# Sums of the up projection chained on VectorE, out of PSUM, with new instruction orders

### What is the reference?

```python
def xattn(q, k, v):
    scaled = einsum('bsd,bse->bde', q, k) / sqrt(512)
    return einsum('bde,bse->bsd', softmax(scaled, axis=1), v)

def ffn(x):
    gate_up = einsum('bsh,oh->bso', x, w_gu)   # w_gu = fp4 value * scale of its group of 128
    gate, up = gate_up[..., :I], gate_up[..., I:]
    y = einsum('bsi,hi->bsh', silu(gate) * up, w_down)
    return y / sqrt(mean(y * y, axis=-1) + 1e-6)

x = x + xattn(layernorm(x), ctx, ctx)
x = x + ffn(layernorm(x))
```

### Which lines change?

For gate all stays as it was: four scaled sums in two parts, one add on GpSimd. For up ScalarE scales only n = 4, and VectorE takes n = 5, 6 and 7 one after the other, each added to the running part as it is read from PSUM. The last of them writes up itself, into `gate_up` in even tiles and into the free half of `part_b` in odd ones, so there is no add on GpSimd for up. VectorE has five sums of a tile in place of four, ScalarE three in place of four. The instruction orders of TensorE, VectorE, ScalarE and GpSimd are new throughout, for the first macro, for the macros in steady state and for the last.

```diff
+        def by_scalar(n):
+            return n < 2 * G - 2 and n % 2 == 0
+        EVENS, ODDS = G - 1, G + 1
+        def up_of(m, t):
+            return gate_up[:, 1, :] if (m * T + t) % 2 == 0 else part_b[:, 1, :]
+        def scaled_count(m, t, n):
+            if by_scalar(n):
+                return (m * T + t) * EVENS + n // 2 + 1
+            return (m * T + t) * ODDS + (n // 2 + 1 if n < 2 * G - 2 else n - G + 2)
...
             def group_sum(m, t, n):
...
-                    if released % 2 == 0:
-                        pe.wait_ge(even_scaled, released // 2 + 1)
-                    else:
-                        pe.wait_ge(odd_scaled, (released + 1) // 2)
+                    before = (released // GROUP_SUMS, released % GROUP_SUMS // (2 * G), released % (2 * G))
+                    pe.wait_ge(even_scaled if by_scalar(before[2]) else odd_scaled, scaled_count(*before))
...
             def scale_odd(m, t, n):
...
-                part = (part_a if g == 1 else part_b)[:, k, :]
-                nc.vector.scalar_tensor_tensor(out=part, in0=sum_bank(m, t, n)[:, :], scalar=gu_scale[:, g, k, t:t + 1],
+                if by_scalar(n - 1):
+                    dve.wait_ge(even_scaled, scaled_count(m, t, n - 1))
+                else:
+                    dve.wait_ge(odd_scaled, scaled_count(m, t, n - 1))
+                part = (part_a if k == 1 or g == 1 else part_b)[:, k, :]
+                out = up_of(m, t) if n == 2 * G - 1 else part
+                nc.vector.scalar_tensor_tensor(out=out, in0=sum_bank(m, t, n)[:, :], scalar=gu_scale[:, g, k, t:t + 1],
                                                in1=part, op0=ALU.mult, op1=ALU.add).then_inc(odd_scaled, 1)
...
             def times_up(m, t):
-                dve.wait_ge(gate_up_done, m * (2 * T) + 2 * t + 2)
+                dve.wait_ge(odd_scaled, scaled_count(m, t, 2 * G - 1))
...
-                nc.vector.tensor_tensor(h[:, :], h[:, :], gate_up[:, 1, :], ALU.mult).then_inc(h_done, 1)
+                nc.vector.tensor_tensor(h[:, :], h[:, :], up_of(m, t), ALU.mult).then_inc(h_done, 1)
...
                 scale_odd(m, 10, 5)
-                if ahead:
-                    normalise2(m + 2, 0, 1)
+                scale_odd(m, 10, 6)
+                scale_odd(m, 10, 7)
                 silu(m, 10)
-                scale_odd(m, 10, 7)
...
-            def add_parts(m, t, k):
-                pool.wait_ge(odd_scaled, m * HALF_SUMS + t * G + 2 * k + 2)
...
+            def add_parts(m, t):
+                pool.wait_ge(odd_scaled, scaled_count(m, t, G - 1))
```

More of the change, by code:

```diff
@@ L487, in ffn @@
                 group_sum(m, 0, 0)
-                down(m - 1, 9, 0)
                 group_sum(m, 0, 1)
                 group_sum(m, 0, 2)
+                down(m - 1, 9, 0)
                 down(m - 1, 9, 1)
@@ L518, in ffn @@
                 group_sum(m, 2, 5)
+                down(m, 0, 0)
                 if attend:
@@ L567, in ffn @@
                 if attend:
-                    mix(m + 1, 1, 0, 3)
-                down(m, 2, 3)
+                    mix(m + 1, 1, 1, 0)
+                    mix(m + 1, 1, 1, 1)
+                down(m, 2, 2)
+                if attend:
+                    mix(m + 1, 1, 1, 2)
                 group_sum(m, 5, 5)
@@ L599, in ffn @@
                     scores(m + 2, 0, 1)
-                down(m, 4, 1)
+                down(m, 3, 3)
+                down(m, 4, 0)
                 group_sum(m, 7, 2)
                 group_sum(m, 7, 3)
-                down(m, 4, 2)
+                down(m, 4, 1)
                 if ahead:
@@ L642, in ffn @@
                     mix(m + 2, 0, 0, 1)
+                    mix(m + 2, 0, 0, 2)
+                group_sum(m, 9, 6)
                 group_sum(m, 9, 7)
+                group_sum(m, 10, 0)
                 if ahead:
-                    mix(m + 2, 0, 0, 2)
                     mix(m + 2, 0, 0, 3)
-                group_sum(m, 10, 0)
+                down(m, 6, 3)
                 group_sum(m, 10, 1)
                 group_sum(m, 10, 2)
+                group_sum(m, 10, 3)
                 if ahead:
                     mix(m + 2, 0, 1, 0)
-                group_sum(m, 10, 3)
-                if ahead:
                     mix(m + 2, 0, 1, 1)
@@ L744, in _ @@
             group_sum(0, 3, 1)
+            group_sum(0, 3, 2)
+            group_sum(0, 3, 3)
             down(0, 0, 0)
[L746 to L751, removed]
             group_sum(0, 3, 4)
             group_sum(0, 3, 5)
-            scores(1, 1, 1)
+            down(0, 0, 1)
             group_sum(0, 3, 6)
             group_sum(0, 3, 7)
+            scores(1, 1, 1)
@@ L757, in _ @@
+            down(0, 0, 2)
             group_sum(0, 4, 0)
-            down(0, 1, 0)
+            down(0, 0, 3)
             group_sum(0, 4, 1)
             scores(1, 1, 2)
+            group_sum(0, 4, 2)
+            group_sum(0, 4, 3)
+            down(0, 1, 0)
+            group_sum(0, 4, 4)
+            group_sum(0, 4, 5)
+            scores(1, 1, 3)
             down(0, 1, 1)
             down(0, 1, 2)
-            group_sum(0, 4, 2)
-            group_sum(0, 4, 3)
-            group_sum(0, 4, 4)
@@ L766, in _ @@
-            scores(1, 1, 3)
+            group_sum(0, 4, 6)
+            group_sum(0, 4, 7)
+            group_sum(0, 5, 0)
             down(0, 1, 3)
-            group_sum(0, 4, 5)
-            group_sum(0, 4, 6)
+            turn_ctx(1, 1, 0)
+            group_sum(0, 5, 1)
             down(0, 2, 0)
-            turn_ctx(1, 1, 0)
-            group_sum(0, 4, 7)
+            group_sum(0, 5, 2)
             down(0, 2, 1)
+            turn_ctx(1, 1, 1)
+            group_sum(0, 5, 3)
             down(0, 2, 2)
-            group_sum(0, 5, 0)
@@ L788, in _ @@
             group_sum(0, 6, 0)
-            down(0, 3, 2)
-            mix(1, 1, 0, 1)
+            mix(1, 1, 0, 2)
             group_sum(0, 6, 1)
             group_sum(0, 6, 2)
-            mix(1, 1, 0, 2)
+            group_sum(0, 6, 3)
             mix(1, 1, 0, 3)
-            group_sum(0, 6, 3)
-            down(0, 3, 3)
             group_sum(0, 6, 4)
+            down(0, 3, 2)
             group_sum(0, 6, 5)
             group_sum(0, 6, 6)
+            down(0, 3, 3)
+            group_sum(0, 6, 7)
@@ L800, in _ @@
+            group_sum(0, 7, 0)
             mix(1, 1, 1, 0)
-            down(0, 4, 0)
-            group_sum(0, 6, 7)
             mix(1, 1, 1, 1)
-            group_sum(0, 7, 0)
-            group_sum(0, 7, 1)
             mix(1, 1, 1, 2)
             mix(1, 1, 1, 3)
+            group_sum(0, 7, 1)
             group_sum(0, 7, 2)
+            down(0, 4, 0)
+            scores(2, 0, 0)
             group_sum(0, 7, 3)
+            group_sum(0, 7, 4)
+            group_sum(0, 7, 5)
             down(0, 4, 1)
@@ L811, in _ @@
             down(0, 4, 2)
-            group_sum(0, 7, 4)
-            scores(2, 0, 0)
-            group_sum(0, 7, 5)
+            scores(2, 0, 1)
+            down(0, 4, 3)
             group_sum(0, 7, 6)
-            down(0, 4, 3)
             group_sum(0, 7, 7)
-            scores(2, 0, 1)
+            group_sum(0, 8, 0)
             down(0, 5, 0)
+            scores(2, 0, 2)
+            group_sum(0, 8, 1)
             down(0, 5, 1)
-            group_sum(0, 8, 0)
-            group_sum(0, 8, 1)
@@ L823, in _ @@
             group_sum(0, 8, 2)
-            scores(2, 0, 2)
             group_sum(0, 8, 3)
+            scores(2, 0, 3)
             group_sum(0, 8, 4)
-            down(0, 5, 2)
             group_sum(0, 8, 5)
             group_sum(0, 8, 6)
-            scores(2, 0, 3)
+            down(0, 5, 2)
             down(0, 5, 3)
-            down(0, 6, 0)
             group_sum(0, 8, 7)
             group_sum(0, 9, 0)
+            down(0, 6, 0)
             group_sum(0, 9, 1)
+            group_sum(0, 9, 2)
@@ L836, in _ @@
             turn_ctx(2, 0, 0)
-            group_sum(0, 9, 2)
+            group_sum(0, 9, 3)
+            group_sum(0, 9, 4)
             down(0, 6, 1)
-            group_sum(0, 9, 3)
-            down(0, 6, 2)
-            group_sum(0, 9, 4)
-            turn_ctx(2, 0, 1)
-            down(0, 6, 3)
-            group_sum(0, 9, 5)
-            group_sum(0, 9, 6)
-            down(0, 7, 0)
-            group_sum(0, 9, 7)
+            group_sum(0, 9, 5)
+            turn_ctx(2, 0, 1)
+            group_sum(0, 9, 6)
@@ L848, in _ @@
+            group_sum(0, 9, 7)
+            group_sum(0, 10, 0)
+            down(0, 6, 2)
             mix(2, 0, 0, 0)
@@ L851, in _ @@
             mix(2, 0, 0, 3)
-            down(0, 7, 1)
-            group_sum(0, 10, 0)
+            group_sum(0, 10, 1)
+            down(0, 6, 3)
             mix(2, 0, 1, 0)
+            group_sum(0, 10, 2)
             mix(2, 0, 1, 1)
-            group_sum(0, 10, 1)
-            group_sum(0, 10, 2)
             group_sum(0, 10, 3)
@@ L860, in _ @@
             mix(2, 0, 1, 3)
+            down(0, 7, 0)
+            down(0, 7, 1)
             down(0, 7, 2)
```

(209 more changed lines are left out.)

498 lines of the change are left out of this document (212 added, 286 removed).

### What did one profiled run look like?

The page is one execution under the profiler, slowest core; times in us unless marked ns, Lnnn a source line. Parts: engine busy times, 40 slices in busy tenths (PEclk is TensorE's granted clock), DMA queues, the critical chain, the costliest instruction groups (busy, mean ns, idle before and its releaser), DMA issues.

```text
span 801.4 us, 11360 instructions
## 1 busy us (share of the span) xinstructions
PE 764.9 (95%) x3497; PEld 480.1 (60%) x3497; DVE 605.4 (76%) x989; ACT 529.6 (66%) x1010; POOL 611.6 (76%) x484
## 2 busy tenths in 40 slices
PE   3876999999999999999999999999999999999997
PEld 2653666655666566665666656665666656554554
DVE  5677987788677976879767886779768786767764
ACT  3676775668575875748766685758757486557663
POOL 3768897788767977889777887679778896676565
PEclk9999999999999999999999999999999999999999
DMA  5032011141002210130101410022101201010101
GB/s 160 27 80 52 28 22 58 21 112 53 1 32 75 53 54 27 20 100 22 45 27 23 109 54 0 31 77 52 54 27 20 59 9 46 3 25 4 50 0 54
DMA packets 51334, 35.41 MB, mean 44 GB/s; under 512 B 38462, under 2 KB 38985, under 8 KB 51273
## 3 DMA queue, kind: packets, MB, share of 16 engines
q1 hardware_dynamic: 51273, 34.68, 15.6%
HBM read 17.89 MB, written 8.39 MB: 33 GB/s over the span
## 4 chain that ended last, share of the span: by engine, by line
PE 86%; DVE 5%; ACT 3%; issue 2%; POOL 2%; DMA 1%; SPq 0%; DVEq 0%; ACTq 0%; POOLq 0%
PE psG L429 18%; PE psG L430 17%; PE psD L361 10%; PE psD L359 10%; PE psD L360 10%; PE psA L359 7%; PE psA L361 6%; PE psA L360 6%; PE psA L395 1%; DVE part_a L964 1%; DMA ctx_sb<-in_ctx_dram 1%; DVE h L978 1%; POOL xn_lo L1771 1%; DVE part_b L964 1%; ACT gateupT L1462 1%
## 5 line engine op out<-in xcount | busy, mean ns | idle before, releaser
L1802 POOL TENSOR_TENSOR gate_up<-part_a,part_b 128x512 f32<-128x512 f32 x176 | 245.2, 1393 | 136.0 <-DVE h L972 91.6
L429 PE MATMUL psG<-xT_hi,gateupT 128*128 128x512 f16 x704 | 270.0, 384 | 7.3 <-issue 3.4
L430 PE MATMUL psG<-xT_lo,gateupT 128*128 128x512 f16 x704 | 266.9, 379 | 0.0
L1434 ACT ACTIVATE part_a<-psG,gu_scale 128x512 f32<-128x512 f32 x176 | 120.4, 684 | 97.8 <-PE psG L430 74.2
L359 PE MATMUL psD<-down_hi,h_hi 128*128 128x512 f32 x352 | 177.6, 505 | 0.4 <-POOL h_lo L1807 0.4
L964 DVE SCALAR_TENSOR_TENSOR part_b<-psG,gu_scale,part_b 128x512 f32<-128x512 f32 x176 | 131.2, 746 | 55.3 <-ACT part_b L1434 28.5
L964 DVE SCALAR_TENSOR_TENSOR part_a<-psG,gu_scale,part_a 128x512 f32<-128x512 f32 x176 | 130.9, 744 | 46.8 <-ACT part_a L1434 35.1
L429 PEld LDWEIGHTS psG<-xT_hi,gateupT 128*128 128x128 f16 x704 | 68.2, 97 | 139.6 <-issue 73.1
L1434 ACT ACTIVATE part_b<-psG,gu_scale 128x512 f32<-128x512 f32 x176 | 120.0, 682 | 47.1 <-PE psG L430 46.2
L361 PE MATMUL psD<-down_lo,h_hi 128*128 128x512 f32 x352 | 139.1, 395 | 0.0
L360 PE MATMUL psD<-down_hi,h_lo 128*128 128x512 f32 x352 | 138.1, 392 | 0.0
(11 more groups left out here) (98 smaller groups left out, 1153.6 us busy)
## 6 DMA issues: line engine op xcount, KB each, us to landing
x_sb<-in_x_dram SPq DMA_DIRECT2D x16, 512.0 KB, 3.5
ctx_sb<-in_ctx_dram SPq DMA_DIRECT2D x16, 512.0 KB, 3.8
out_dram<-x SPq DMA_DIRECT2D x7, 1024.0 KB, 4.3
out_dram<-x SPq DMA_DIRECT2D x4, 256.0 KB, 2.0
gu_words<-_ffn_gate_up_packed_dram SPq DMA_DIRECT2D x1, 704.0 KB, 7.2
xT_hi<-xn_hi SPq DMA_TRANSPOSE x32, 2.5
xT_lo<-xn_lo SPq DMA_TRANSPOSE x32, 2.5
dn_words<-n_L_ffn_down_packed_dram SPq DMA_DIRECT2D x1, 352.0 KB, 5.2
```

Source lines behind the costliest of these rows:

```text
L429: nc.tensor.matmul(sum_bank(m, t, n)[:, :], w, xT_hi[m % 2][:, g, :], start=True, stop=False)
L430: nc.tensor.matmul(sum_bank(m, t, n)[:, :], w, xT_lo[m % 2][:, g, :], start=False, stop=True).then_inc(group_sums, 1)
L1434: nc.scalar.activation(part, sum_bank(m, t, n)[:, :], ACT.Copy, scale=gu_scale[:, g, k, t:t + 1]).then_inc(even_scaled, 1)
L1802: nc.gpsimd.tensor_tensor(gate_up[:, k, :], part_a[:, k, :], part_b[:, k, :], ALU.add).then_inc(gate_up_done, 1)
```

### How fast was the old version?

| | |
|---|---|
| median of 3 runs | 804.05 us (803.61 to 804.10) |
| the profiled execution | 803.18 us, its span 801.4 us |
| TensorE matmul busy | 764.9 us, 95% of the span |
| VectorE busy | 605.4 us, 76% |
| ScalarE busy | 529.6 us, 66% |
| GpSimd busy | 611.6 us, 76% |
| mean granted TensorE clock | 0.996 |
| of the chain that ended last: TensorE | 86% |

### What was predicted before the run?

The prediction took TensorE, busy 99.85 of 100 us in steady state, to set the time. It summed -2 us at the start, -0.8 at the end and +0.8 in the middle to 2 us less: 802.0 us, range 797 to 808.

### Faster or slower?

About level: a run takes 0.37% less time than it did.

The changed kernel takes 801.26 us, median of 12 runs (800.00 to 802.99), against 803.75 us for the kernel before in the same session: ratio 0.9963, 95% interval 0.9950 to 0.9977, so 2.5 us faster. A second session gave 801.17 against 803.88 us, ratio 0.9969 (0.9956 to 0.9982). The profiled execution took 802.13 us, its span 800.3 us.

A forecast was written before the change was run, and what follows sets the result against it.

The forecast's parts named there:

- the middle, forecast to lose 0.8 us: Steady state: no matmul is taken away, so it can only become longer, by 0.8 us in the forecast's sum.
- TensorE sets the time, the long middle can't become shorter.: Steady state, 250 to 350 us: TensorE is busy 99.85 of 100 us; only a new wait could change the middle, lengthening it.
- forecast 87: Steady state: VectorE's busy time per 100 us goes from 78 to about 87, still under TensorE.
- 66 us forecast for VectorE: Whole run: 88 sums of 746 ns move to VectorE, about 66 us of busy time.
- Waits for banks cost 0.5 to 1 us more.: Middle: three sums in a row on VectorE hold all three banks for 2.2 us; waits cost about 0.5 to 1 us.
- The rival, late banks at 0.7 us per macro and 808 us: All eight macros: loaded in-order VectorE releases banks late, about 0.7 us per macro, 808 us; slower by over 0.2%: chance 0.33.
- The new order wins about 2 us between 40 and 80 us.: Start, 40 to 80 us: TensorE idles for 12 of 40 us; the new order may win about 2 us of it.
- From 80 to 100 us VectorE is nearly full.: First tiles, 80 to 100 us: VectorE already busy 18.8 of 20 us, and each tile asks 0.75 us more.
- The add leaves the chain at the end: 0.8 us.: Very end: the 1.30 us add leaves, one 0.75 us sum and silu come in; about 0.8 us is gained.

### Why was the prediction right, and where its steps failed?

**Total and range.** Forecast was 802.0 us (797 to 808), 2 us faster; measured 801.26 us, 2.5 us faster. That the total came so close was luck in part: the 2 us hoped for at the start didn't come, and the middle, forecast to lose 0.8 us, gained 1.3.

**The main cause.** The rows go through in eight macros, 0 to 7. Macros 1 to 7 take 631.0 us in place of 633.5 us. In macros 1 to 6, 1.33 us shorter, the scores of the attention and pieces of down no longer wait for their operands: their late starts add up to 0.5 us in place of 3.0, as GpSimd's low parts and ScalarE's reads are ready in time. The sums, which wait for VectorE to empty a PSUM bank, come late by 3.1 us in place of 2.4, so they took back a part. In the last macro, 1.15 us shorter, 1.08 us is won in its last two tiles and behind them, where sums and the last low part of h no longer keep TensorE waiting. This is read from the traces; no run separates what GpSimd's 88 fewer adds do for it from what its new order does. The rest of the run gives nothing reliable: start and macro 0 together end 1.38 us later than before in one trace of the changed kernel and 0.66 us earlier in another. With the 2.48 us that makes 1.1 and 3.1 us, around the measured 2.5. The kernel before with only the new start order measured 803.80 us, no difference.

**Chain or orders?** Neither brings it by itself. With the chain put into the old orders the kernel took 834.43 us, 30 us slower; with the new orders and no chain 873.82 us, 70 us slower. What was measured as a gain is the pair. This doesn't show that the chain is better than the best order without it.

**"TensorE sets the time, the long middle can't become shorter."** This step failed, by little where it looked: the four macros in the middle took 374.08 us before and 373.94 after, though VectorE went from 78.1 to 85.8 us busy in 100 (forecast 87) and GpSimd from 79.5 to 64.7. The price of the moved sums held too: 66 us forecast for VectorE, 66.4 measured (328.5 us for all sums, 262.1 before). But macro 1 was 0.74 us shorter and macro 6 0.45 us: at 99.8% busy there still was something to win, in late starts of 0.1 to 0.3 us that the busy time hides. The forecast had no term for it.

**"Waits for banks cost 0.5 to 1 us more."** This held in macros 1 to 6: the late starts of sums there went from 2.4 to 3.1 us (3.0 in a second trace of the changed kernel). The list of named waits says the opposite, from 0.6 us to none, but the same sum in macro 6 starts 0.53 us behind the matmul ahead of it before, with a wait named, and 0.52 us after, without one. The cost was hidden under the larger gain at the scores. The same chain in the old orders raised the named waits to 15.0 us, so it is the new orders that keep this cost small. The rival, late banks at 0.7 us per macro and 808 us, came true, several times over, in that kernel and not in the changed one.

**"The new order wins about 2 us between 40 and 80 us."** This step failed. The first sum starts at 66.64 us before and at 66.75 us after with the same granted clock of 0.66 from 27 to 32 us; the changed kernel's clock falls once more near 58 us, and what that costs no run tells. In another execution of the changed kernel the clock stayed at 1.00 there and the first sum started at 64.74 us, 2.01 us earlier, but that differs from run to run of one and the same kernel.

**"From 80 to 100 us VectorE is nearly full."** That was named and not put into the sum; it should have been. From the first sum of macro 0 to that of macro 1 it took 102.5 us in place of 101.2, with VectorE at 85.0 in place of 80.2 us busy, and waits for the sums of 1.3 us in place of 0.7.

**"The add leaves the chain at the end: 0.8 us."** Right in kind, and a little small: from the first sum of the last macro's tile 9 to the end it took 26.55 us before and 25.47 after, 1.08 us less. These lines of the timelines (start, us, engine, line, operation) show the end of the last tile, in the kernel before:

```profile
789.14 1.29 POOL L1802 TENSOR_TENSOR gate_up<-part_a,part_b 128x512 f32<-128x512 f32 x1 [1.54 <-DVE part_b L964]
790.46 0.69 DVE L978 TENSOR_TENSOR h<-h,gate_up 128x512 f32<-128x512 f32 x1 [1.40 <-POOL gate_up L1802]
...
791.89 1.29 POOL L1807 TENSOR_TENSOR h_lo<-h,h_hi 128x512 fp32r<-128x512 f32 x1 [1.47 <-ACT h_hi L1446]
```

and in the changed one:

```profile
787.74 0.75 DVE L978 SCALAR_TENSOR_TENSOR part_b<-psG,gu_scale,part_a 128x512 f32<-128x512 f32 x1
...
789.20 0.69 DVE L992 TENSOR_TENSOR h<-h,part_b 128x512 f32<-128x512 f32 x1
...
790.63 1.29 POOL L1818 TENSOR_TENSOR h_lo<-h,h_hi 128x512 fp32r<-128x512 f32 x1 [2.85 <-ACT h_hi L1484]
```

The low part of h begins 1.26 us earlier. TensorE had waited for it: its next matmul stood idle for 0.40 us, and with the overlap of records started 0.56 us late, the one behind it 0.10. In the changed kernel it comes in time, and no more than that 0.66 us is won by it. With the chain in the old orders that late start is 0.2 us, with the new orders and no chain 1.5 us, so it is the chain that shortens it here. Two sums of the last tile, late by 0.28 and 0.08 us before, start on time as well, which makes 1.02 us of the 1.08. Near 735 us, where VectorE does two residual adds in 1.41 us in both kernels, TensorE's longest named wait falls from 1.13 to 0.49 us, but other waits take its place: with the same matmuls ahead, tile 5 begins 31.81 us after the macro's first sum before and 31.72 us after.

### What carries over to other kernels?

Moving work from one engine to another and ordering the streams are one change when the engines run in order: judged apart, both halves of this one lose (30 and 70 us), and together they gain 2.5. Where TensorE is 99.8% busy, compare the times at which the same matmul starts in both kernels, stage by stage; the shares hide waits of some tenths of a microsecond, and a list of named waits can leave them out: here they are the whole gain of six macros. Ask of each late matmul what it waited for; the engine that was loaded (VectorE) is not the one that gave the time back. At the end of a kernel, a shorter chain is worth only the wait that the engine behind it really had.

### What did the runs show of the hardware?

TensorE's clock early on moves the whole run. Two executions of the changed kernel differ by 2.1 us in their span (800.3 and 798.2), and 2.01 us of it is there at the first sum. At 27 us the slower one is 0.90 us behind: its matmuls of 0.63 us, in place of 0.40, last until some 17 us and not 15. Then its granted clock is 0.66 from 27 to 32 us, that is, part of the stretch is at 1.2 GHz, against 1.00, and that adds the other 1.1 us. TensorE had been busy for 6.85 and 6.57 of the 10 us ahead of it, so the busy time there doesn't tell the two runs apart; why the clock falls in one and not in the other stays open.

VectorE's sums out of PSUM lasted 717 to 754 ns, all 440 of them. The operations of the changed kernel that make h, with both inputs in SBUF, had a median of 682 or 683 ns and a maximum of 1674 to 1786 ns. So the chain moved work into the form that isn't held up: their means, 744 and 746 ns before, are 746 to 749 ns after, though their number rose from 352 to 440. The Trainium skill, "SBUF — State Buffer", section "SBUF: two separate sides", says that VectorE with two SBUF inputs and GpSimd take a shared pair of ports by an exclusive lock: the one that comes second waits until the other's instruction ends. The trace agrees with that: the longest of these operations exceed their median by 1.0 to 1.1 us, no more than one add of 1365 ns on GpSimd, and each of the 19 that lasted over 800 ns had a GpSimd operation running when it started, and ended 0.54 to 0.55 us after that one's end. One of them:

```profile
305.30 1.53 POOL L1813 TENSOR_TENSOR gate_up<-part_a,part_b 128x512 f32<-128x512 f32 x1 [2.06 <-DVE part_b L978]
305.59 1.79 DVE L992 TENSOR_TENSOR h<-h,gate_up 128x512 f32<-128x512 f32 x1
```
